# Duplicate search inside the adjacency build, one round a range, and head-contiguous row terms

## The diff under test

The search's three matmuls a round become two, with operands of 10 rows, and a round is placed ahead of each of the 40 ranges of the build (one or two rounds, by a value of the table). SyncE loads a round's operands from DRAM into one of two small buffers. ScalarE evaluates a round: it squares the 128 x 512 differences and, for each of the four chunks, sums relu(OOB - OOB x square) into a column of `late`, which is then nonzero for an edge that a later one overrides. GpSimd adds `late` to the address of a chunk just before it scatters it, and waits for that chunk's flag. The share of scatters beside the build (EARLY) goes from 0.8 to 0.6. The column and row terms of the projection are stored by head instead of by node tile, and only the row terms are transposed and written to DRAM, so that the terms of one head and part lie in one piece of 5,120 (or 2,560) bytes; before, each tile's 512 bytes lay apart.

The diff, without declarations and the constant patterns:

```diff
@@ -28,9 +28,8 @@
 U3 = 3
 RND = 80
 U8 = 8
-U16 = 16
 PACK = 512
-EARLY = 0.8
+EARLY = 0.6
@@ -255,13 +257,6 @@
                         sp.dma_start(flat[q, g * P * P:(g * P + rows) * P].rearrange("(c j) -> c j", j=P),
                                      s16[q][0:rows, g * P:(g + 1) * P]).then_inc(s_st, 16)
                 sp.wait_ge(s_st, 16 * (2 * NG + 1))
-                for i in range(8):
-                    cols = slice(i * RIGHT // 8, (i + 1) * RIGHT // 8)
-                    sp.dma_start(right[:, cols], flat[:, cols]).then_inc(s_flat, 16)
-                for q in range(2):
-                    sp.dma_start(left[4 * q:4 * q + 4, :].rearrange("u (r j) -> u r j", j=P),
-                                 flat[q, :].rearrange("(r u j) -> u r j", u=4, j=P)).then_inc(s_flat, 16)
-                sp.wait_ge(s_flat, 160)
 
             @block.tensor
             def _(pe):
@@ -323,18 +318,19 @@
                 ch(v.scalar_tensor_tensor(codeT[:, :], dstT[:, :], float(NT), aT[:, :], ALU.mult, ALU.add))
...
                 ch(v.tensor_copy(table[:, T + 2:T + 3], some))
+                turns, r0, r1 = row[:, 7, 0:1], row[:, 7, 1:2], row[:, 7, 2:3]
+                ch(v.tensor_copy(turns, table[:, T + 5:T + 6]))
+                ch(v.tensor_scalar(r0, e0, 2.0, None, ALU.mult))
+                ch(v.tensor_scalar(r1, many, 2.0, -1.0, ALU.mult, ALU.add))
+                ch.wait()
+                each = row[:, 2:4, :]
+                for i in range(2):
+                    ch(v.tensor_scalar(each[:, i, :], row[:, 4, :], turns, float(i), ALU.mult, ALU.add))
+                ch.wait()
+                ch(v.tensor_scalar(each, each, r1, r0, ALU.min, ALU.add))
+                ch.wait()
+                ch(v.tensor_copy(table[:, 2 * NW + 12:4 * NW + 12].rearrange("a (i q) -> a i q", i=2), each))
                 ch(v.tensor_tensor(table[:, T + 3:T + 4], e0, some, ALU.add))
                 ch(v.tensor_tensor(row[:, 6, 4:5], many, some, ALU.subtract))
                 ch.wait()
@@ -398,12 +401,18 @@
             return e0 * U8, many
 
-        def last_wins(g, m, later):
+        def last_wins(g, m, later, ready=None):
 
             lo, many = scatter_range(g, later)
 
             def write(i, w, c, opening):
-                g.tensor_copy(m["wi"][w][:, :], widx[:, ds(c, 1)]).then_inc(m["s_wc"], 1)
+                if ready is not None:
+                    hold(g, ready, i + 5)
+                    g.tensor_tensor(m["wf"][w][:, :], late[:, ds(c, 1)], wcell[:, ds(c, 1)], ALU.add).then_inc(m["s_wf"], 1)
+                    hold(g, m["s_wf"], i + 1)
+                    g.tensor_copy(m["wi"][w][:, :], m["wf"][w][:, :]).then_inc(m["s_wc"], 1)
+                else:
+                    g.tensor_copy(m["wi"][w][:, :], wcell[:, ds(c, 1)]).then_inc(m["s_wc"], 1)
                 g.tensor_copy(m["wv"][w][:, :], ewT[:, ds(c, 1)]).then_inc(m["s_wc"], 1)
                 if not opening:
                     hold(g, m["s_wd"], i * 16)
...
         with Phase() as ph:
             ohc = ph.sb("ohc", [P, U3, CELLS], f16)
             ohl = ph.sb("ohl", [P, U3, P], f16)
             near = ph.sb("near", [P, 2, NG * P], f32)
             scattering = scatter_memory(ph)
-            acc = ph.ps("acc", [P, 8, 4 * P])
-            s_oh, s_used, s_out, s_D, s_free, s_late, s_widx, s_near = (
-                ph.sem(n) for n in ("oh", "used", "out", "D", "free", "late", "widx", "near"))
+            junk = ph.sb("junk", [P, 4, P], f32)
+            acc = ph.ps("acc", [P, 6, 4 * P])
+            psD = [ph.ps(f"psD{w}", [P, 4 * P]) for w in range(2)]
+            s_oh, s_used, s_out, s_D, s_sq, s_late, s_near = (
+                ph.sem(n) for n in ("oh", "used", "out", "D", "sq", "late", "near"))
+            s_row = [ph.sem(f"row{w}") for w in range(2)]
+            s_cells = ph.sem("cells")
             s_x = ph.sem("x")
             block = ph.enter_context(nc.Block())
             NB = len(DSPLIT)
             bank = lambda b, side: acc[:, side * NB + b, 0:(DSPLIT[b][1] - DSPLIT[b][0]) * NT]
 
-            RL = U16 // 4
-
-            def late_range(eng):
+            def turns_of(eng):
 
                 T = 2 * NW + 5
-                first = eng.value_load(table[0:1, T:T + 1], min_val=0, max_val=RND // RL - 1)
-                many = eng.value_load(table[0:1, T + 1:T + 2], min_val=1, max_val=RND // RL)
-                return first, many
+                return eng.value_load(table[0:1, T:T + 1], min_val=1, max_val=2)
+
+            def round_of(eng, q, i):
+
+                r = eng.value_load(table[0:1, ds(i * NW + (2 * NW + 12 + q), 1)])
+                return nc.s_assert_within(r, 0, RND - 1, skip_runtime_bounds_check_because=
+                                          "the table of rounds is limited to the last chunk's")
 
             def packed(eng, q):
 
@@ -462,12 +477,26 @@
 
             @block.gpsimd
             def _(g):
-                g.wait_ge(s_widx, 1)
-                last_wins(g, scattering, 0)
+                turns = turns_of(g)
+                last_wins(g, scattering, 0, s_late)
+                hold(g, s_late, turns * (NW * 4) + 4)
+                g.tensor_tensor(wcell[:, :], late[:, 0:NG * P], wcell[:, :], ALU.add).then_inc(s_cells, 1)
 
             @block.sync
             def _(sp):
                 rows_in(sp, XB, x, s_x)
+                sp.sem_inc(s_D, 1)
+                turns = turns_of(sp)
+                for q in range(NW):
+                    w = q % 2
+                    with sp.Fori(0, turns) as i:
+                        r = round_of(sp, q, i)
+                        sp.wait_ge(s_D, turns * q + i + 1)
+                        four = flat[:, ds(r * (4 * P), 4 * P)]
+                        sp.dma_start(right[0:2, w, :], four).then_inc(s_row[w], 16)
+                        for k in range(2):
+                            sp.dma_start(left[2 + 4 * k:6 + 4 * k, w, :], four[k, :].rearrange("(u j) -> u j", j=P)
+                                         ).then_inc(s_row[w], 16)
                 sp.wait_ge(s_x, 32)
 
             @block.scalar
@@ -478,8 +507,22 @@
 
                 for q in range(2):
                     close_codes(q)
+                a.sem_inc(s_late, 4)
+                turns, e0 = turns_of(a), scatter_range(a, 0)[0]
                 done = 0
                 for q in range(NW):
+                    with a.Fori(0, turns) as i:
+                        n = turns * q + i
+                        found = nc.s_assert_within(e0 + n * 4, 0, 8 * RND - 4, skip_runtime_bounds_check_because=
+                                                   "the range starts below RND rounds and has at most RND of them")
+                        hold(a, s_D, n + 2)
+                        hold(a, s_late, n * 4 + 4)
+                        a.activation(junk[:, :, :], psD[q % 2][:, :].rearrange("p (u j) -> p u j", j=P),
+                                     ACT.Square).then_inc(s_sq, 1)
+                        hold(a, s_sq, n + 2)
+                        for u in range(4):
+                            a.activation(junk[:, u, :], junk[:, u, :], ACT.Relu, bias=oob[:, 0:1], scale=-float(OOB),
+                                         accum_out=late[:, ds(found + u, 1)]).then_inc(s_late, 1)
                     done = a.snap(a.to_reg(done + threes_of(packed(a, q))), min_val=2, max_val=NW * NCH)
                     hold(a, s_used, done * U3 + U3)
                     for b, (d0, d1) in enumerate(DSPLIT):
@@ -490,18 +533,6 @@
 
             @block.vector
             def _(v):
-                start, many = late_range(v)
-                with v.Fori(0, many) as i:
-                    for e in range(RL):
-                        hold(v, s_D, i * RL + e + 1)
-                        c = chunk((start + i) * U16 + 4 * e, NG * P - 4)
-                        v.tensor_reduce(least[:, ds(c, 4)], acc[:, e, :].rearrange("p (u j) -> p u j", j=P), AX.X, ALU.min,
-                                        apply_absolute_value=True).then_inc(s_free, 1)
-                hold(v, s_free, many * RL + RL)
-                v.tensor_scalar(least[:, :], least[:, :], 0.0, float(OOB), ALU.is_equal, ALU.mult).then_inc(s_late, 1)
-                v.wait_ge(s_late, 1)
-                v.tensor_tensor(widx[:, :], least[:, :], wcell[:, :], ALU.add).then_inc(s_widx, 1)
-
                 coming, before = packed(v, 0), 0
                 for q in range(NW):
                     first, threes = first_of(coming), threes_of(coming)
@@ -522,20 +553,8 @@
             def _(pe):
                 pe.sem_inc(s_used, U3)
                 pe.sem_inc(s_out, 2 * NB)
-                pe.sem_inc(s_free, RL)
-                start, many = late_range(pe)
-                with pe.Fori(0, many) as i:
-                    for e in range(RL):
-                        r = nc.s_assert_within((start + i) * RL + e, 0, RND - 1, skip_runtime_bounds_check_because=
-                                               "the range of sixteens ends at the last chunk")
```

(83 more changed lines are left out.)

## The computation

```python
def gat_conv(x, W, al, ar, b, src, dst):              # twice, 8 heads of 32
    h = (x @ W).reshape(N, H, D)
    el, er = einsum('nhd,hd->nh', h, al), einsum('nhd,hd->nh', h, ar)
    e = leaky_relu(el[src] + er[dst], 0.2)
    ex = exp(e - segment_max(e, dst)[dst])
    alpha = ex / segment_sum(ex, dst)[dst]
    return elu(segment_sum(alpha[:, :, None] * h[src], dst).reshape(N, H * D) + b)
...
W = zeros((256, 256)).at[src, dst].set(edge_weight)   # an edge given twice: the last one stays;
x = x + relu(layernorm(x)) @ W                        # indices out of the matrix are dropped
...
# L2: h = relu(mean of the neighbours @ wn + h @ wr + b), three times, then three dense layers
# L3: outs = [gat_head(x, src, dst, W[h], a[h]) for h in range(4)]; elu(elu(...))
```

## Where the time went without the edit

| | |
|---|---|
| time, median of 3 runs | 2660.51 us (2654.41 to 2661.87) |
| the profiled execution's own time | 2648.86 us |
| its span | 2647.1 us |
| busy in the span: PE, DVE, ACT, POOL | 1811.9, 1698.8, 1311.1, 277.7 us |
| the build's PE matmuls (L552) x1161 | 248.2 us busy |
| the build's DVE one-hots (L515 and L517), each x387 | 213.9 and 104.0 us busy, 553 and 269 ns each |
| first instruction of ACT after the first stage | 28.84 us |
| stretch 340 to 345 us, the last whole one of the build | DVE 4.84 us busy in 16 instructions, PE 4.84 in 25 |
| indirect DMAs of the scatter (L411) | 104 in all, 82 before 480 us |
| load of the row terms, 640 KB, issue to landing | 17.7 us (median of 32) |
| the same of 320 KB | 6.5 us (median of 16) |

### Profiler output for the unedited kernel

The page is one execution under the profiler, slowest core; times in us unless marked ns, Lnnn a source line. Parts: engine busy times, 40 slices in busy tenths (PEclk is TensorE's granted clock), DMA queues, the critical chain, the costliest instruction groups (busy, mean ns, idle before and its releaser), DMA issues. The chain is left out here.

```text
span 2647.1 us, 65180 instructions
## 1 busy us (share of the span) xinstructions
PE 1811.9 (68%) x21985; PEld 1393.1 (53%) x21985; DVE 1698.8 (64%) x3940; ACT 1311.1 (50%) x1892; POOL 277.7 (10%) x479
## 2 busy tenths in 40 slices
PE   5998860767767740666776723999597896278882
PEld 1333230766766630666766722666344795178772
DVE  5899974777767764677777774111234226679887
ACT  0023434777767623777777723211212235389884
POOL 1444404221000004000000000000000000400000
PEclk9999985888888875888888966999898998689996
DMA  1000000232213100223221012000000101010001
GB/s 57 1 1 1 1 8 14 25 27 22 24 23 27 13 9 10 27 25 26 22 25 24 15 45 74 1 0 0 1 5 0 39 20 51 1 27 23 20 21 79
DMA packets 75101, 55.22 MB, mean 21 GB/s; under 512 B 10214, under 2 KB 72332, under 8 KB 74472
## 3 DMA queue, kind: packets, MB, share of 16 engines
q1 hardware_dynamic: 69992, 44.26, 11.0%
q0 software_dynamic: 4880, 7.80, 0.9%
HBM read 43.35 MB, written 8.69 MB: 20 GB/s over the span
## 5 line engine op out<-in xcount | busy, mean ns | idle before, releaser
L1089 PE MATMUL ps<-R,M 128*128 128x132 f16 (+1 forms) x8640 | 851.9, 228 | 391.2 <-DVE M L1002 176.7
L958 ACT ACTIVATE Rm<-rows,cB 128x1280 bf16<-128x1280 f32 (+1 forms) x832 | 893.3, 1153 | 259.4 <-DVE M L1002 187.0
L1089 PEld LDWEIGHTS ps<-R,M 128*128 128x128 f16 x8640 | 772.2, 101 | 407.8 <-issue 298.4
L1002 DVE TENSOR_TENSOR M<-Rm,C 128x1280 f16<-128x1280 bf16 (+1 forms) x832 | 556.8, 690 | 285.0 <-PE ps L1097 176.2
L1097 PE MATMUL ps<-HB,C 128*128 128x66 f16 x6400 | 641.6, 201 | 104.9 <-issue 104.9
L1097 PEld LDWEIGHTS ps<-HB,C 128*128 128x128 f16 x6400 | 603.2, 102 | 120.6 <-issue 120.6
L1361 PE MATMUL psA<-R,C 128*128 128x512 f16 (+1 forms) x1200 | 252.5, 349 | 94.4 <-POOL ones L1413 40.4
L552 PE MATMUL acc<-ohc,ohl 128*128 128x420 f16 (+1 forms) x1161 | 248.2, 349 | 24.6 <-DVE ohl L517 15.2
L515 DVE TENSOR_SCALAR ohc<-cells,near 128x1280 f16<-128x1280 f16 x387 | 213.9, 553 | 19.2 <-PE acc L552 18.2
L1361 PEld LDWEIGHTS psA<-R,C 128*128 (+1 forms) x1200 | 118.8, 99 | 191.1 <-issue 106.8
L1005 DVE SCALAR_TENSOR_TENSOR M<-rows,cN,C 128x1280 f16<-128x1280 f32 x128 | 198.1, 1548 | 31.4 <-PE ps L1097 30.8
(11 more groups left out here) (268 smaller groups left out, 2162.7 us busy)
## 6 DMA issues: line engine op xcount, KB each, us to landing
rows<-rowd SPq DMA_DIRECT2D x32, 640.0 KB, 17.7
rows<-rowd SPq DMA_DIRECT2D x16, 320.0 KB, 6.5
xd<-R SPq DMA_DIRECT2D x1, 2560.0 KB, 8.4
xr<-xd SPq DMA_DIRECT2D x20, 128.0 KB, 2.0
xd<-HB SPq DMA_DIRECT2D x1, 2560.0 KB
xr<-xd POOLq DMA_DIRECT2D x1, 2560.0 KB, 9.3
R<-in_x SPq DMA_DIRECT2D x1, 2432.0 KB
R<-in_x POOLq DMA_DIRECT2D x1, 2432.0 KB, 10.0
```

The lines of the kernel that those rows point to most:

```text
L958: a.activation(Rm[:, s % SG, :], rows[:, p % 2, :], ACT.Relu, bias=cB[:, ds(h + s * nh, 1)]).then_inc(s_R, 1)
L1002: v.tensor_tensor(M[:, u, :], Rm[:, u, :], Cs, ALU.min).then_inc(s_M if s in ONE else s_cut, 1)
L1089: m = pe.matmul(region(p % 2, r), lhsT, rhs, start=first, stop=True, skip_group_check=True)
```

## Timing with the edit

The kernel now needs 10.5% less time.

The kernel after takes 2378.05 us (median of 4 runs, 2377.58 to 2379.18) beside 2657.74 us before (4 runs): ratio 0.8948, 95% interval 0.8932 to 0.8964. The forecast was 2611 us; the change brought 280 us where 49 were expected.

A forecast was written before the change was run, and what follows sets the result against it. The build was taken as bound by VectorE, with ScalarE the limit in short ranges of its second half. Terms -44 + 6 + 20 + 5 - 36 = -49 us gave 2611 us, range 2582 to 2640 us.

The forecast's parts named there:

- In the steady state the load is already hidden: Attention stages: beyond each stage's first row load, the new 5,120-byte pieces were given no gain.
- The waits for the three first row loads: Start of the three attention stages: 48.2 us of waiting, put at 4 us a load with 5,120-byte pieces, so 36 us go.
- The search no longer stands ahead of the build: Ahead of the build: first one-hot starts near 31 us instead of near 75, so about 44 us leave the critical path.
- 6 us back for the first search round: Build start: small loads issued behind the 2.4 MB load of x, needed before TensorE's first chunk, cost 6 us.
- 20 us back for the 40 search rounds in the build: Build's second half: ScalarE limits short ranges, about 0.6 us in each of 25, a little in others; 20 us cost.
- The slower outcome that was feared: Build: each round holds its range, 2.6 us in each of 40, +104 us, about 2696 us; chance of slower 0.04.
- 5 us for 16 more scatters beside the first attention: First attention: about 16 more scatter writes run beside it and cost some 5 us; early ones end inside the build.

## Afterwards

### Why the prediction was wrong

The main cause: the old row loads, 1,280 pieces of 512 bytes (ten places 8 KB apart in DRAM, each read for 128 partitions), kept the DMA engines for 16 us of each part of an 8-head attention. In that time the packets of TensorE's instruction queue did not get through: of 43 between 500 and 900 us, 14 began inside a load, one in each, and each in its last 1.2 us, where 24 would have begun inside by chance. TensorE ran out of instructions for 7 us on average, 30 times and 211 us in all, each time a multiple of 256 instructions after the last, and went on 1.2 to 1.6 us after an instruction packet had landed. VectorE and ScalarE stopped behind it, and the clock granted to TensorE fell from 1.00 to 0.50 of its 2.4 GHz within the gap looked at. The contiguous load has 128 pieces and is over in 2.4 us. With the new row terms alone, the kernel before goes from 2652.65 to 2390.02 us; with the rest of the change alone it takes 2657.21 us (both with a further edit in the build that costs some 9 to 12 us). Shown in both directions: cutting the same 512-byte loads into four, each issued when the last had landed, gave 146 us though the rows landed later, and loads of such pieces that nothing reads, put into the new kernel so that the DMA engines were again kept for 16 us a part, brought 194 us back (one run). Shorter loads of that kind, of 9 to 11 us, brought back 14 to 88 us.

Step by step:

- "In the steady state the load is already hidden" is the step that failed: it put every row load but the first of each attention at nothing. It was true of the data: ScalarE waited for rows three times in the whole kernel, before and after. It left out what else goes over the DMA engines. The signs were in the profile before: TensorE's waits for "issue" ahead of the attention's two matmul groups, where a data wait has a releaser (below); the granted clock of 0.8 in stages full of matmuls; and nearly 44,000 matmuls and weight loads in a program whose instruction queue has 156 packets of 16 KB. Of the 274 us by which the attention stages got shorter, 31 were the waits for the three first row loads; some 243 came inside the stages, 211 of them as the stops on instructions in the two 8-head attentions.

```profile
PE ps L1097 <- issue: 104.9, 15, 11.4
PE ps L1089 <- issue: 100.4, 15, 10.7
```

- The waits for the three first row loads were forecast 36 us shorter, with 4 us a load put in without a row that showed it. They fell from 48.2 to 17.6 us, 31 us, and the loads land after 3.9 us. Right but for 5 us.
- The search no longer stands ahead of the build, which begins 44 us earlier: measured 43.0 (75.8 to 32.8 us). Right.
- 6 us back for the first search round, whose small loads queue behind the load of x: VectorE waited 8.4 us for TensorE there, 2 us more than forecast.
- 20 us back for the 40 search rounds in the build, with ScalarE as the limit of short ranges: mis-sized, and the wrong engine. ScalarE's five instructions cost 2.2 us a range, as estimated, but it still waited 124.9 us for TensorE. In a short range of the new kernel the switch keeps TensorE some 2 us: 1.16 us of sequencer time ahead of the round, 0.6 us for the two matmuls, 0.23 us behind. A short range had taken 4.3 us and not the 3.75 us that the forecast put for six chunks, and now takes 5.0. The build grew by 33 us (271.6 to 304.7), 8 of them the first round, and the stage's end by 4 us (5.0 instead of 0.8 us from the last evacuation to the next stage). With the 3.5 us by which the stages from there to the first row load got longer, the 43 us became 2.2 at the first row load. The slower outcome that was feared, 2.6 us more in each of 40 ranges, did not come: a short range grew by 0.7 us.
- 5 us for 16 more scatters beside the first attention: nothing of it can be seen. With 40 of them that stage took 470.3 us in the new kernel, with 24 of them 469.9 in the kernel before with the new row terms.

The Trainium skill, "Runtime: NRT & Kernel Launch", section "Instruction fetch mechanics", says that an engine's sequencer fetches its program by itself over its own DMA queue in 16 KiB blocks of 256 instructions, and calls the cost mostly hidden. The trace agrees on the blocks (16,384 bytes each, stops a multiple of 256 instructions apart, a packet every 6.4 us in the new kernel's first attention) and, in the new kernel, on the hiding; under a 16 us burst it was not hidden, and there the measurement decides.

### What to carry to other kernels

A DMA that no engine waits for can still be on the critical path when an engine runs long straight-line code: look for matmul groups whose idle time ends in "issue", beside DMA transfers of many small pieces at the same moment. The test is in the records: such a stop lies at a multiple of 256 instructions from the last and ends just after a packet of the instruction queue. Make the pieces of such loads few and large, or issue the load in short parts one after another. Work moved into the gaps of a pipelined loop has to be priced at the sequencer of the engine that turns the loop (here 2 us of TensorE a range for 0.6 us of matmuls), not only by the engine that computes it.

### What the runs showed of the hardware that was not expected

- The instruction fetch gave way almost wholly to a burst on another queue. The Trainium skill, "DMA: Bandwidth & Descriptors", section "Queues, rings and completion order", has each DMA engine take turns between the queues it has work for, at packet granularity. A packet of that section is a group of descriptors, 9 to 17 as a rule and 64 at most. A load of 1,280 pieces gives each of the 16 DMA engines 80 of them if they are shared out evenly; by the page's figures and the load's 16 us a fetch would wait, by an estimate, up to 3.4 us at 17 and up to 13 us at 64. In the old kernel the next fetch began 14.6 to 17.0 us after the start of a load, so the usual size does not fit. Why the turn came so late is open: the runs show that it happens and what it costs, not the mechanism. With loads of the same length that go from DRAM to DRAM and that nothing reads, it was less strict: between 500 and 900 us 23 of 47 fetches began inside one (27 by chance), 18 of them more than 1 us before its end, and TensorE's stops in the first attention came to 91.6 instead of 105.4 us.
- From the start of the last instruction packet before a stop of the old kernel to the start of the one that ended it, TensorE began 484 to 517 instructions, the first stop of each stage left out: about two packets of 256 are what it had ahead.
- A 512-byte packet took longer the farther apart its neighbours lay in DRAM: loads from DRAM to DRAM that nothing reads moved 1,920 at 2 KB in 8.7 us, 1,280 at 4 KB in 9.5 us and at 8 KB in 11.1 us, and the old row loads to SBUF, 1,280 also 8 KB apart, took 16.1 us.
- A lower and an upper bound on the one table value that each of three engines loads per range made the build 9 to 12 us longer.
